# Row buffers for all experts, and a second feed-forward stage of its own that routes a pair of blocks in advance

### Which function is being tuned?

```python
    def _L0_ffn_ref(x, router_w, rg, ru, rd, sg, su, sd):
        ...
        capacity = max(int(CAP_FACTOR * T / E), 1)
        ...
        topk_p, topk_i = jax.lax.top_k(probs, K)
        ...
        order = jnp.argsort(~sel, axis=1, stable=True)
        dispatch = order[:, :capacity]
        ...
        xg = xf[dispatch]
        gate = jax.nn.silu(jnp.einsum('ech,ehi->eci', xg, rg))
        up = jnp.einsum('ech,ehi->eci', xg, ru)
        eout = jnp.einsum('eci,eih->ech', gate * up, rd)
        w = jnp.take_along_axis(wdense.T, dispatch, axis=1)
        contrib = eout * (w * valid)[..., None]
        routed = jnp.zeros_like(xf).at[dispatch.reshape(-1)].add(contrib.reshape(-1, h))
        shared = jax.nn.silu(x @ sg) * (x @ su) @ sd
        return shared + SCALE * routed.reshape(b, s, h)

    def _L1_ffn_ref(x, gw, gb, w1, b1, w3, b3, w2, b2, sw1, sb1, sw3, sb3, sw2, sb2):
        ...
            scores = jax.nn.softmax((xf @ gw + gb).astype(jnp.float32), axis=-1)
            scores_g = scores.reshape(T, GROUPS, E // GROUPS)
            group_scores = jnp.sum(jax.lax.top_k(scores_g, 2)[0], axis=-1)
            gidx = jax.lax.top_k(group_scores, TOPK_GROUPS)[1]
            ...
            indices = jax.lax.top_k(masked, TOPK)[1]
            weights = jnp.take_along_axis(original_scores, indices, axis=1) * ROUTE_SCALE
        ...
        def body(y, p):
            w1e, b1e, w3e, b3e, w2e, b2e, we = p
            h = jax.nn.silu(xf @ w1e + b1e) * (xf @ w3e + b3e)
            return (y + we[:, None] * (h @ w2e + b2e), None)
        ...
        z = jax.nn.silu(xf @ sw1 + sb1) * (xf @ sw3 + sb3) @ sw2 + sb2
        return (y + z).reshape(shape)
```

### What was edited?

In the first feed-forward `got` has a buffer for each of the 8 experts; all are loaded once the rows are sent, before the weights of experts 3 to 7. The stores that fill `rows_by_slot` and `rows_by_token` with blanks and zeros come from 80 partitions and in longer rows; the zeros lie in the end of `rows`, so what writes there (the last block's `normalise`, the numbering) waits for the stores. The second feed-forward has a function of its own, with no loops on the engines: routing for two blocks (8 batches) at once and one pair ahead, with the instructions `max` and `match_replace` for one batch each; the weights of all tiles loaded one after the other into `opening` and into the second half of `wb`, which the table of block 1 takes later, and rounded and split before the first tile; and `xh` and `xl` hold the split inputs of all blocks.

```diff
-        blank = sb("blank", [SLOT, ROW])
-        zero = sb("zero", [S, D])
-        got = sb("got", [SLOT, 3, 4, ROW])
+        blank = sb("blank", [BLANKS, ROW])
+        zero = rows[:, (B - BLK) * 2 * ROW:(B - BLK) * 2 * ROW + QB * D]
+        got = sb("got", [SLOT, E, 4, ROW])
...
-            sp.dma_start(rows_by_slot.rearrange("(a p) r -> p a r", p=SLOT), bc(blank[:, :], 1, 4 * E)).then_inc(inited, 16)
+            sp.dma_start(rows_by_slot.rearrange("(a p) r -> p a r", p=BLANKS),
+                         bc(blank[:, :], 1, E * CAPACITY // BLANKS)).then_inc(inited, 16)
             sp.wait_ge(blank_made, 2)
             for k in range(2):
-                sp.dma_start(rows_by_token[k].rearrange("(s b) d -> s b d", b=B), bc(zero[:, :], 1, B)).then_inc(inited, 16)
+                sp.dma_start(rows_by_token[k].rearrange("(s q b) d -> s q (b d)", q=QUARTERS, b=QB),
+                             bc(zero, 1, QUARTERS)).then_inc(inited, 16)
             for p in range(2, shared_parts + per * AHEAD):
                 part_load(p)
 
-            def slots_load(e):
-                if e >= 3:
-                    sp.wait_ge(put[e % 3], 64 * (e // 3))
-                sp.dma_start(got[:, e % 3, :, :],
+            sp.wait_ge(sent_in, 16 * 2 * B)
+            for e in range(E):
+                sp.dma_start(got[:, e, :, :],
                              rows_by_slot[e * CAPACITY:(e + 1) * CAPACITY].rearrange("(j p) r -> p j r", p=SLOT)
-                             ).then_inc(got_in[e % 3], 16)
-
-            sp.wait_ge(sent_in, 16 * 2 * B)
-            for e in range(3):
-                slots_load(e)
-            for e in range(AHEAD, E):
-                for half in range(per):
-                    part_load(shared_parts + per * e + half)
-                slots_load(e)
+                             ).then_inc(got_in[e], 16)
+            for p in range(shared_parts + per * AHEAD, PARTS):
+                part_load(p)
...
+            pool.wait_ge(inited, 48)
             for k in range(2):
                 pool.iota(sent[:, :, k, D + 1:ROW].bitcast(U32), [[1, B], [0, ROW - D - 1]], base=B * S * k,
-                          channel_multiplier=B).then_inc(consts_made, 1)
-            pool.wait_ge(consts_made, 7)
-            pool.wait_ge(inited, 48)
+                          channel_multiplier=B).then_inc(numbered, 1)
+            pool.wait_ge(numbered, 2)
...
+def grouped_ffn_phase(nc, name, x, ident, w, gate, scratch):
...
+    SPLIT_LAG, DOWN_LAG, Y_LAG, TURN_LAG = 2, 3, 4, 5
+    TILES = C * NBLK
+    PARTS = [(c, min(C, c + PART)) for c in range(0, C, PART)]
...
+        wb = sb("wb", [D, 2, ROUTED, TOK])
+        early = wb[:, 1, :, :].rearrange("p c t -> p (c t)")
...
+        def whole(p):
+            size = 3 * PART * D
+            flat = opening[:, :] if p == 0 else early[:, (p - 1) * size:p * size]
+            c0, c1 = PARTS[p]
+            return flat.rearrange("p (k c d) -> p k c d", k=3, c=PART)[:, :, 0:c1 - c0, :]
+
+        def ended(g):
+            return g // C if 0 <= g < TILES and g % C == C - 1 else None
+
+        xn_at, turn_at, split_at, low_at, logits_at = {}, {}, {}, {}, {}
+        for n in range(2, NBLK):
+            at = 2 * C * (n // 2 - 1) + 4 * (n % 2)
+            xn_at[at] = n
+            turn_at[at + 1] = n
+            split_at[at + 2] = n
+            logits_at[at + 3] = n
+            low_at[at + 3] = n
+        shift_at, expo_at, score_at, keep_at, top_at, weight_at = {}, {}, {}, {}, {}, {}
+        w_turn_at, wT_at = {}, {}
+        for p in range(1, PAIRS):
+            at = 2 * C * (p - 1)
+            shift_at[at + 8] = p
+            expo_at[at + 9] = p
+            score_at[at + 10] = p
+            keep_at[at + 12] = p
+            top_at[at + 14] = p
+            weight_at[at + 16] = p
+            w_turn_at[at + 18] = 2 * p
+            wT_at[at + 19] = 2 * p
+            w_turn_at[at + 23] = 2 * p + 1
+            wT_at[at + 24] = 2 * p + 1
+
+        @block.sync
+        def _(sp):
+            def part_load(p):
+                c0, c1 = PARTS[p]
+                for k, key in enumerate(("wg", "wu", "wd")):
+                    sp.dma_start(whole(p)[:, k, :, :], w[key][:, c0:c1, :]).then_inc(part_in[p], 16)
+            def weights_spread(n):
+                sp.wait_ge(wT_ready, n + 1)
+                sp.dma_start(scratch[n % 2][0:E, :], wT[:, n % 2, :]).then_inc(wT_out, 16)
+                sp.wait_ge(wT_out, 16 * (n + 1))
+                if n == 1:
+                    sp.wait_ge(w_split, 3 * len(PARTS))
+                if n >= 2:
+                    sp.wait_ge(hw_ready, ROUTED * (n - 1))
+                for two in range(2):
+                    sp.dma_start(wb[64 * two:64 * two + 64, n % 2, :, :],
+                                 scratch[n % 2][0:E, :].rearrange("(c two) t -> two c t", two=2)[two].partition_broadcast(64)
+                                 ).then_inc(wb_in[n % 2], 16)
+
+            sp.dma_start(router[:, :], w["router"]).then_inc(router_in, 16)
+            sp.dma_start(brouter[:, :], w["brouter"].partition_broadcast(S)).then_inc(router_in, 16)
+            part_load(0)
+            part_load(1)
+            sp.dma_start(bg[:, :], w["bg"]).then_inc(weights_in, 16)
+            sp.dma_start(bu[:, :], w["bu"]).then_inc(weights_in, 16)
+            sp.dma_start(bd[:, :], w["bd"]).then_inc(weights_in, 16)
+            sp.dma_start(bshared[:, :], w["bshared"]).then_inc(weights_in, 16)
+            for p in range(2, len(PARTS)):
+                part_load(p)
+            for n in range(NBLK):
+                weights_spread(n)
+
...
+            def shift_logits(p):
+                dve.wait_ge(logits_ready, 2 * p + 2)
+                logits = p_r[:, 0:QB * E].rearrange("p (b e) -> p b e", b=QB)
+                step(nc.vector.tensor_tensor(prob[:, :, :], logits, bc(brouter[:, :], 1, QB), ALU.add))
+                step(nc.vector.tensor_reduce(col[:, 0, :], prob[:, :, :], AX.X, ALU.max))
+                nc.vector.tensor_tensor(prob[:, :, :], prob[:, :, :], bc(col[:, 0, :], 2, E), ALU.subtract).then_inc(shifted_ready, 1)
+
+            def group_scores(p):
+                dve.wait_ge(expo_ready, p + 1)
+                step(nc.vector.tensor_reduce(col[:, 1, :], expo[:, :, :], AX.X, ALU.add))
+                step(nc.vector.reciprocal(col[:, 2, :], col[:, 1, :]))
+                step(nc.vector.tensor_tensor(prob[:, :, :], expo[:, :, :], bc(col[:, 2, :], 2, E), ALU.mult))
+                p4 = prob[:, :, :].rearrange("p b (g k) -> p b g k", k=4)
+                for far, at in ((1, 0), (2, 3), (3, 5)):
+                    mark(nc.vector.tensor_tensor(pairs[:, :, :, at:at + 4 - far], p4[:, :, :, 0:4 - far], p4[:, :, :, far:4], ALU.add))
+                settle()
+                step(nc.vector.tensor_reduce(score[:, :, 0:8], pairs[:, :, :, :], AX.X, ALU.max))
+
+            def keep_groups():
+                for b in range(QB):
+                    mark(nc.vector.max(top[:, b, :], score[:, b, 0:8]))
+                settle()
+                step(nc.vector.memset(top[:, :, 4:8], ABSENT))
+                for b in range(QB):
+                    mark(nc.vector.match_replace(score_hit[:, b, :], top[:, b, :], score[:, b, :], HIT))
+                settle()
+                step(nc.vector.tensor_scalar(bound[:, :, :], score_hit[:, :, 0:8], HIT, 3.0, ALU.is_equal, ALU.mult))
+                step(nc.vector.scalar_tensor_tensor(kept[:, :, 0:E].rearrange("p b (g k) -> p b g k", k=4), bc(bound[:, :, :], 3, 4), -1.0,
+                                                    prob[:, :, :].rearrange("p b (g k) -> p b g k", k=4), ALU.add, ALU.min))
+
+            def top_experts():
+                for b in range(QB):
+                    mark(nc.vector.max(top[:, b, :], kept[:, b, 0:E]))
+                settle()
+                step(nc.vector.memset(top[:, :, 4:8], ABSENT))
+
+            def weights_of(p):
+                for b in range(QB):
+                    mark(nc.vector.match_replace(kept_hit[:, b, :], top[:, b, :], kept[:, b, :], HIT))
+                settle()
+                if p > 0:
+                    dve.wait_ge(w_turned, 2 * p)
+                nc.vector.scalar_tensor_tensor(weight[:, :, :], kept_hit[:, :, 0:E], HIT, prob[:, :, :],
+                                               ALU.is_equal, ALU.mult).then_inc(weight_ready, 1)
+
...
+            normalise(0)
+            normalise(1)
+            low_x(0)
+            low_x(1)
+            dve.wait_ge(router_in, 32)
+            shift_logits(0)
+            group_scores(0)
+            keep_groups()
+            top_experts()
+            weights_of(0)
+            for p in range(len(PARTS)):
+                split_weights(p)
+            dve.wait_ge(weights_in, 64)
+            for g in range(TILES):
+                if g in xn_at:
+                    normalise(xn_at[g])
+                if g in low_at:
+                    low_x(low_at[g])
+                if g in shift_at:
```

(34 more changed lines are left out.)

287 lines of the change are left out of this document (added).

### What did one profiled run look like?

The page is one execution under the profiler, slowest core; times in us unless marked ns, Lnnn a source line. Parts: engine busy times, 40 slices in busy tenths (PEclk is TensorE's granted clock), DMA queues, the critical chain, the costliest instruction groups (busy, mean ns, idle before and its releaser), DMA issues. The chain is left out here.

```text
span 6467.7 us, 117098 instructions
## 1 busy us (share of the span) xinstructions
PE 5589.6 (86%) x40832; PEld 3686.0 (57%) x40832; DVE 4453.7 (69%) x12146; ACT 3253.6 (50%) x4807; POOL 1778.2 (27%) x1263
## 2 busy tenths in 40 slices
PE   6999999978559999999999566687496999999996
PEld 4666666647435555555555355455496566665663
DVE  6777777756356666666666577544676877788775
ACT  3666666644324444444444343333354566666664
POOL 2222222204122222222222023344364222222220
PEclk9999999988769999999999778788798999999998
DMA  3333333321133333333332133266232332333320
GB/s 78 74 72 73 74 74 74 75 63 34 38 94 78 78 78 78 78 78 78 77 76 66 42 64 62 68 192 170 91 111 81 74 73 66 71 70 75 74 61 22
DMA packets 220512, 494.21 MB, mean 76 GB/s; under 512 B 35531, under 2 KB 154242, under 8 KB 219773
## 3 DMA queue, kind: packets, MB, share of 16 engines
q1 hardware_dynamic: 214341, 483.03, 30.8%
q0 software_dynamic: 5632, 4.23, 0.3%
HBM read 262.45 MB, written 12.97 MB: 43 GB/s over the span
## 5 line engine op out<-in xcount | busy, mean ns | idle before, releaser
L850 PE MATMUL a_max<-a_stack,a_qblk 96*100 96x482 f32 (+1 forms) x4608 | 2003.3, 455 | 115.5 <-DVE a_mx L671 35.9
L550 ACT ACTIVATE a_probs<-a_scores 128x800 f32<-128x800 f32 (+1 forms) x1536 | 1281.5, 838 | 1019.9 <-PE a_scores L867 657.0
L863 PE MATMUL a_scores<-a_qblk,a_stack 128*128 128x400 f32 (+1 forms) x4608 | 1379.1, 372 | 5.9 <-POOL a_qblk L455 2.9
L665 DVE CUSTOM_DVE_ANT_0 a_dump<-a_max,a_mqf 100x482 f32<-100x482 f32 (+1 forms) x1536 | 978.7, 657 | 426.6 <-PE a_max L850 395.4
L850 PEld LDWEIGHTS a_max<-a_stack,a_qblk 96*100 96x100 f32 x4608 | 767.5, 167 | 746.6 <-issue 207.2
L671 DVE CUSTOM_DVE_ANT_0 a_dump<-a_max,a_penq 100x482 f32<-100x482 f32 (+1 forms) x1536 | 956.3, 657 | 274.0 <-PE a_max L850 252.5
L657 DVE TENSOR_REDUCE a_mx<-a_max 100x1 f32<-100x482 f32 (+1 forms) x1536 | 941.9, 655 | 260.1 <-PE a_max L850 242.3
L879 PE MATMUL a_pv<-a_probs,a_v_aug 128*32 128x200 f32 x18432 | 1052.1, 340 | 3.4 <-ACT a_probs L548 2.1
L863 PEld LDWEIGHTS a_scores<-a_qblk,a_stack 128*128 128x128 f32 (+1 forms) x4608 | 840.3, 186 | 181.6 <-issue 52.6
L548 ACT ACTIVATE a_probs<-a_scores,a_kbias 128x800 f32<-128x800 f32 (+1 forms) x768 | 697.6, 926 | 409.4 <-PE a_scores L863 409.1
L431 POOL TENSOR_TENSOR a_klo<-a_kf,a_khi 128x1444 fp32r<-128x1444 f32 x96 | 316.4, 3296 | 1507.8 <-ACT a_khi L511 1062.9
(11 more groups left out here) (390 smaller groups left out, 7314.5 us busy)
## 6 DMA issues: line engine op xcount, KB each, us to landing
a_stack<-a_khi SPq DMA_DIRECT2D x768, 180.5 KB, 3.4
a_ctxT<-in_ctxT_dram SPq DMA_DIRECT2D x128, 722.0 KB, 8.3
a_stack<-a_klo SPq DMA_DIRECT2D x384, 180.5 KB, 3.6
f_wb<-weights_by_token SPq DMA_DIRECT2D x16, 1600.0 KB
f_wb<-weights_by_token SPq DMA_DIRECT2D x64, 400.0 KB
a_ctxn<-in_ctxn_dram SPq DMA_DIRECT2D x32, 704.0 KB
a_mt_i<-in_mask1T_dram SPq DMA_DIRECT2D x32, 600.0 KB, 6.9
a_mq_i<-in_mask_dram SPq DMA_DIRECT2D x32, 564.1 KB
```

The source lines that it names most:

```text
L550: act.activation(out_, in_, ACT.Exp, scale=scale).then_inc(sc_free, 1)
L665: nc.vector.tensor_tensor_reduce(dump[:, k % 2, 0:n], src, mqf[:, b % 2, o:o + n], 1.0, -3.0e38, ALU.mult, ALU.max, out_).then_inc(mx_free, 1)
L850: pe.matmul(to[0:S, 0:n], qblk[0:96, b % 2, HALF * h + head, :], stack[0:96, b % 2, g, o:o + n], start=True, stop=True).then_inc(mx_full, 1)
L863: ins = pe.matmul(out_, stack[:, b % 2, 2 * h + g, kt * D:kt * D + r], qblk[:, b % 2, HALF * h + 4 * g:HALF * h + 4 * g + 4, :].rearrange( ...
```

### How fast was the old version?

| | us |
|---|---|
| median of 3 runs | 6456.21 |
| profiled execution, its own time | 6469.54 |
| its span | 6467.7 |
| PE busy in the span | 5589.6 (86%) |
| DVE busy | 4453.7 (69%) |
| ACT busy | 3253.6 (50%) |
| POOL busy | 1778.2 (27%) |

### Faster or slower?

The kernel now needs 4.6% less time.

The changed kernel took 6163.2 us (median of 4 runs, 6158.55 to 6167.71) beside 6459.57 us of the kernel before in the same comparison: ratio 0.9537, with an interval of 0.9515 to 0.9559. It is 296 us faster, where 250 had been forecast, and lies 2 us under the stated range.

A forecast was written before the change was run, and what follows sets the result against it. The prediction took waits for data, not an engine, to bound both stages; 6456 - 78 (rows) - 12 (opening stores) - 160 (second stage) = 6206 us, predicted as 6210, with a range of 6165 to 6265.

The forecast's parts named there:

- the three terms of the sum: Savings forecast for both feed-forwards: 78 us for expert row waits, 12 for opening stores, 160 for the second stage.
- the step on the second stage's opening: Second feed-forward's opening: some ten microseconds longer from routing two blocks and splitting all weights, hidden by table load and late weights.
- the sum's 6206: Whole kernel: 6456 - 78 - 12 - 160 = 6206 us, from which 6210 was predicted.
- the prediction's first sentence: Both feed-forward stages: the kernel is bound by waits for data, not by an engine; no size given.
- First stage, the rows: First feed-forward's experts: a row buffer per expert removes TensorE's five waits for rows, all 78 us.
- Opening stores: First feed-forward's opening: longer zero rows and an even blank split halve ScalarE's 25.5 us wait for weights, saving 12 us.
- Second stage, from the first multiplication on: Second feed-forward's tiles: 435 us become 275, three pairs and a last one of 59, saving 160 us.
- The pair's 72: Second feed-forward, two blocks: 66 us of VectorE's work, 72 with lumps of routing that hold up a tile.
- routing with normalisation: VectorE in a pair of the second feed-forward: some 55 instructions on eight batches, estimated with normalisation at 22 us.
- The way to a slower kernel: Second feed-forward's routing: 32 top-eight and replace instructions a pair cost 4 us each, not about 0.2; some 490 us more.

### Why was the prediction too cautious?

The direction was right, and the time, 6163.2 us, fell 2 us below the range of 6165 to 6265. The gain was 296 us instead of 250: the three terms of the sum named the right waits but were sized too small, and the step on the second stage's opening, put at nought, was wrong. By trace and runs the rows gave 11.6 us more than forecast, the stores 3.6, the second stage's tiles 12.5 and its opening 14.5, which is 42 of the 43 us between the sum's 6206 and the time.

**Main cause.** The second feed-forward is 189 us of the 296: with its new function alone in the old kernel the time fell from 6459.9 to 6270.9 us. It is two causes together. In the old function GpSimd waited 13.4 to 14.2 us before each of the seven later blocks for the table of weights by token, which routing finished too late; with only the handing over of the tables put back to that late point, the changed kernel took 80 us more (6243.2 us), with waits of 11.5 to 14.7 us before six blocks. And VectorE's routing was on the path, some 38 us for two blocks before and 10 after: when the old function read a ready table in every block, a block still took 48.7 us instead of 57.9, with VectorE busy 42.4 of 49 us; and with 16 us of repeated routing added to each of three pairs of the new function, a pair took 87.2 us instead of 70.0. So the prediction's first sentence, that the stage is bound by waits for data and not by an engine, holds only in part here.

**First stage, the rows (78 us forecast, 89.6 measured with the row buffers alone).** The mechanism held: expert e+3's rows could be loaded only after expert e's had been scattered. The prediction took off the five waits of 78.1 us and nothing else. But the stretch over the experts fell by 88 us, since TensorE ran slower there before: its granted clock was 0.70 in a window of 25 us before and 1.00 in one after. After each wait the products began at the lower of the two levels. These lines of TensorE's timeline before, the last two 2.7 us apart, show it:

```profile
1648.42 1.06 PE L2054 MATMUL f_t<-ident,f_got 125*128 125x125 f32 x4 [15.37 <-DMA f_got<-rows_by_slot]
...
1650.12 0.62 PE L2082 MATMUL f_g<-f_gh,f_wg_hi 128*128 128x500 f32 x1
...
1652.84 0.39 PE L2082 MATMUL f_g<-f_gh,f_wg_hi 128*128 128x500 f32 x1
```

A 128x500 product took 0.62 us, the next starting 0.41 later, against 0.39 and 0.22 a few products on, and a transpose's median went from 415 to 269 ns with the change. The Trainium skill, "TensorE: Matmul & The Clock Gate", section "Part 1: The HAM clock gate", names these two levels, 1.2 and 2.4 GHz; the trace agrees. Over the whole stretch TensorE was busy 86.8 us before and 76.9 after for the same products. So a wait's price is its length and the slow products behind it, here (88 - 78) / 5 = 2 us for each wait.

**Opening stores (12 us forecast, 15.6 measured in the trace).** The prediction said that longer zero rows and an even split of the blanks should halve ScalarE's wait for the weights behind them: it fell from 25.5 to 9.2 us. With the old stores put back it was 25.6, and the first stage 15.6 us longer. The blanks, 2062.5 KB, moved at 86 GB/s from 125 partitions and at 250 to 270 from 80; that alone is some 16 us by an estimate from these rates. The two forms were not run one by one, so the zeros' share stays open.

**Second stage, from the first multiplication on (435 us before and 275 after forecast).** Before it was 440.1 us (3687.9 to 4128.0), because the first seven blocks took 413 us and not 405, the first alone 63.6. After it was 267.6. A pair was put at 72 us and took 70.0, the last one at 59 and took 59. The pair's 72 was partly luck: it was built on 66 us of VectorE's work, and VectorE was busy 58.3, since routing with normalisation, put at 22 us, took 14.3 (10.4 and 3.9). What came near 70 was TensorE, busy 64.5 us, whose work the prediction had counted only as the pace of tiles without routing, 58 us. Its clock over the stage's tiles rose from 0.81 to 0.97 and its busy time fell from 303 to 252 us; how much of the gain that is was not separated. The term is 172.5 us instead of 160.

**Second stage, up to the first multiplication.** This is the step that failed. The prediction said that routing two blocks and splitting all weights would lengthen the opening by some ten microseconds, hidden behind the table's load. The opening became 14.5 us shorter (62.6 to 48.1). The 32 statistics ran in a loop before, one every 0.49 us, of which 0.20 us idle in each turn, 15.5 us in all; written out they overlap and take 6.3 us. VectorE's timeline, before and then after:

```profile
3626.32 0.30 DVE L1266 BATCH_NORM_STATS2 f_stats<-x_res  x1 [0.20 <-issue]
3626.81 0.29 DVE L1266 BATCH_NORM_STATS2 f_stats<-x_res  x1 [0.20 <-issue]
```

```profile
3494.14 6.28 DVE L2387 BATCH_NORM_STATS2 f_stats<-x_res 100x6 f32<-100x128 f32 x32 [0.95 <-PEq L71]
```

That the new function has no loops on the engines was known and not priced. From the last statistic to the first copied table took 24.5 us before and 20.4 after, though eight batches are routed instead of four; the table's way from there to its first use fell from 22.7 to 21.4.

**The rest.** The row buffers alone (89.6 us) and the second stage alone (189.0) sum to 278.6 us, and the stores' 15.6 make 294.2 of 296.4. So close a sum is partly chance, as the row buffers' gain alone is known to 75 to 102 us only, but no large cause is left unnamed. The profiles hide this: the kernel before's shows 22 us of waits in its dense tiles that no other execution with the same code has, and the part behind the second stage, the same in all kernels, took 2330.5 to 2368.9 us from one execution to another.

**The way to a slower kernel.** Per-batch top-eight and replace instructions of 4 us each would have brought the kernel to about 6700 us; they took 0.15 to 0.18 us.

**Not tried.** What the loading of all weights at once is worth by itself, and the written-out statistics by themselves, were not run alone; the second's share is read from the trace.

### What carries over to other kernels?

When two causes hold one stage, such as a table that comes late and routing that fills the engine that makes it, taking away one gives less than its waits show (67 us here, where the waits summed to some 96), and both together can give more than the sum: price a stage by the pace that is left, not by the waits that go, and count the work of every engine for that pace. A ring of buffers whose refill waits for the very end of an earlier item's work costs a full round trip for each item; count that, and the slow products that follow each pause of TensorE. Before reading a difference from two single profiles, look at a stretch that the change doesn't touch.

### What did the runs show of the hardware that was not expected?

- A store from 125 partitions kept a share of 0.3 of the DMA engines busy (86 GB/s), one of the same bytes from 80 partitions 0.9 and more (250 to 270 GB/s). SyncE was held 32.2 us in issuing the two zero stores behind the old blanks and 9.2 us in the new form, so what it issues next starts late even though nothing waits on a semaphore.
- A loop around one 0.29 us instruction of VectorE cost 0.20 us of idle time for each turn; written out, the same 32 instructions overlapped, one every 0.20 us (6.3 us in all).
- A top-eight over 32 columns and 100 partitions took 0.18 us, a replacement over 36 columns 0.18 us with a load of the values of 0.08 us ahead of it.
- Layers with the same instructions took 2330.5 to 2368.9 us from one execution to the next, in kernels that differ only before them.
